# Expert tiles taken in pairs: 28 units of 256 rows with a feature-major first product, 15 single tiles, and one-hots in blocks of two

## The chip, the cores and the metric

One Trainium2 chip, of which the program uses a single core. The metric is the device time of one launch in microseconds (us). Float32 data; TensorE products that need more than one pass of precision split an operand into a rounded part ("hi", type fp32r) and what is left of it ("lo").

## The reference

Two batches of 2048 tokens of width 256 (4096 rows in all) pass through four residual blocks: a banded attention, a mixture of experts, a linear attention, and the same mixture of experts again (same weights). The mixture is

```python
logits = x @ Wg + bg                              # 8 experts
vals, idx = top_k(softmax(logits / 5.0), 2)       # 2 experts per token
gates = mask / (sum(mask) + 1e-9)
h = gelu(x @ W1[e] + b1[e])                       # 256 -> 512, erf form
y = sum_e gates[e] * (h @ W2[e] + b2[e])          # 512 -> 256
```

where x is the layer-normed input and y is added to the residual. Only the two chosen experts of a token have a gate that isn't zero, so 8192 (token, expert) pairs are to be computed.

## The kernel before

Five programs follow each other, each a block that all engines enter and leave together: `attention`, `mixture(1)`, `linear_attention`, `mixture(2)`; the two mixtures are the same code and `mixture(2)` has one more stage in front (`mixture_rows`), which the change leaves alone. A mixture has two stages that matter here.

`mixture_slots` sorts the pairs. VectorE finds the two best experts of each token, their gates, how many tokens each expert has and at which of its 128-row tiles each pair comes to lie (71 tiles, `SLOT_TILES`: the 64 that the pairs fill exactly, and 7 more because each expert begins a tile of its own). Then the list is inverted on TensorE: in four quarters of 16 pair columns, VectorE makes the one-hots `in_tile` (which tile), `in_place` (which row of it) and their product with the token tile's number (`of_pair`, whose second half ScalarE makes), and TensorE multiplies them, 64 matmuls of 128x144 (line 1081). In SBUF the pair column is the innermost dimension, so TensorE, which reads one column a time, steps over 16 bf16 values (32 bytes) from element to element. The result, `idx`, is the list of rows to gather, and `expert` and `order` are two lists that go by tile. Beside it SyncE loads the low parts of the weights (four transfers of 2 MB), b2 (1 MB) and b1 (2 MB: all 128 partitions get the same 8 x 512 values); the stage ends when all have landed.

`mixture_experts` does the work, written out for the 71 tiles, with all engines synchronised by counting semaphores:

- GpSimd (POOL) gathers the 128 rows of a tile from DRAM by an indirect DMA (`gather`, line 1128; ring of 8 buffers `xg`) and adds the finished rows to the output by another indirect DMA (`add`, line 1135). Its order is: 8 gathers, then for each tile s gather(s+8), add(s). gather(s+8) waits until tile s is gated (`f_ys`).
- SyncE holds the adds apart (`free`, lines 1150 to 1160). Two adds may touch the same row if they belong to different experts, so add(s) may start when add(s-2) and all before it have landed, and, if the expert has changed between s-1 and s (read from `order`), also add(s-1). Adds 1 and 2 always wait for the one ahead of them.
- TensorE: `product` of tile s with W1 (6 matmuls of 512 columns: two chunks of 128 rows of x, for hi x hi, hi x lo, lo x hi; the tokens are the stationary operand and the weights move), `turn` of tile s+1 (2 transposes), `product` of tile s-1 with W2 (12 matmuls of 256 columns), and 4 transposes of the biased hidden rows (line 1281).
- ScalarE rounds x (`round_slots`), applies Gelu twice to the 512 hidden values (once rounded, once not) and multiplies by the gate (line 1192). VectorE adds b1 (line 1219), b2 (line 1227) and makes the low parts (lines 1206 and 1233).

## Time and profile before

| | us |
|---|---|
| median of 3 runs (1037.99 to 1042.03) | 1039.29 |
| the profiled execution | 1038.19 |
| its span, first to last instruction | 1036.4 |
| TensorE busy | 883.0 (85%) |
| VectorE busy | 620.4 (60%) |
| GpSimd busy | 498.1 (48%) |
| ScalarE busy | 437.4 (42%) |
| first mixture: sorting from 207.6, first gather 243.6, last add issued 504.2 | |
| second mixture: sorting from 733.1, first gather 768.0, last add issued 1027.6 | |

In the slices of the page TensorE shows a nine in nearly all of the two expert stages, and its granted clock is full there but for their first slice; in the sorting ahead of them it is half. A busy share says nothing about who waits for whom: GpSimd's row is lower than TensorE's, yet an indirect DMA's duration counts only the issue, and gaps of 0.3 us between its instructions count as idle.

### The profile page before, as it was taken

The page shows a single profiled execution, that of the slowest core. Times are in us where ns is not written, and L with a number is a line of the kernel's source. Part 1 is how long each engine was busy: PE and PEld are TensorE (multiplying, and loading weights), DVE is VectorE, ACT ScalarE, POOL GpSimd, SP SyncE. Part 2 cuts the span into 40 slices and gives each one's busy share as a digit, 9 for nine tenths or more (in the row PEclk, how much of TensorE's full clock was granted, in tenths as well). Part 3 has the DMA queues.
Part 4 walks back from the last instruction along what each step waited for, and adds up shares of the span by engine and source line. Part 5 has one row for each costly group of instructions (what it writes and reads, how often), then busy time and mean ns, then how long its engine had stood idle before and what let it go on. Part 6 is the DMA issues. An engine that isn't in the chain of part 4 may idle for free. (4 is left out here: it accounts for less than half of the span.)

```text
span 1036.4 us, 20439 instructions
## 1 busy us (share of the span) xinstructions
PE 883.0 (85%) x5496; PEld 764.2 (74%) x5496; DVE 620.4 (60%) x1667; ACT 437.4 (42%) x859; POOL 498.1 (48%) x335
## 2 busy tenths in 40 slices
PE   4899997447999999999269996968379999999994
PEld 4788997324999899999257776954149999999994
DVE  7886764473555565555177765863635655565552
ACT  2445553222555555555123332314315555555552
POOL 1457654003777777786221110000025777777873
PEclk9899998555999999999769998989659999999997
DMA  9544453194444444454350000238943444444443
GB/s 308 201 164 163 144 194 111 61 337 156 68 74 77 80 79 77 76 81 64 73 153 21 0 0 1 82 121 264 317 187 64 74 78 77 80 76 77 81 72 36
DMA packets 85008, 115.26 MB, mean 111 GB/s; under 512 B 15344, under 2 KB 71280, under 8 KB 84400
## 3 DMA queue, kind: packets, MB, share of 16 engines
q0 software_dynamic: 27264, 37.82, 22.5%
q1 hardware_dynamic: 54976, 74.38, 21.0%
q10 hardware_dynamic: 2672, 1.85, 0.7%
q8 instruction: 51, 0.84, 0.3%
q14 instruction: 45, 0.37, 0.1%
HBM read 66.81 MB, written 47.22 MB: 110 GB/s over the span
## 5 line engine op out<-in xcount | busy, mean ns | idle before, releaser
L1128 POOL DMA_INDIRECT m_xg<-row_table,m_idx x142 | 159.2, 1121 | 275.1 <-POOLq L903 154.2
L1233 DVE TENSOR_TENSOR m_ht_lo<-m_ht,m_ht_hi 128x512 fp32r<-128x512 f32 x142 | 98.4, 693 | 148.5 <-ACT m_ht L1185 148.5
L1184 ACT ACTIVATE m_ht_hi<-bank 128x512 fp32r<-128x512 f32 x142 | 85.1, 599 | 208.0 <-PE bank L1281 207.9
L1135 POOL DMA_INDIRECT sum<-m_y_sc,m_idx x71 | 115.1, 1621 | 41.5 <-SPq L1157 20.5
L1135 POOL DMA_INDIRECT out_x<-m_y_sc,m_idx x71 | 113.5, 1599 | 41.7 <-SPq L1157 22.4
L243 PE MATMUL bank<-w_hi,m_xt_hi 128*128 x284 | 102.7, 443 | 1.1 <-ACT m_xt_hi L1171 1.1
L243 PE MATMUL bank<-w_hi,m_ht_hi 128*128 x568 | 102.0, 302 | 1.5 <-ACT m_ht_hi L1184 1.5
L1219 DVE TENSOR_TENSOR m_h<-bank,m_b 128x512 f32<-128x512 f32 x142 | 97.1, 684 | 5.7 <-PE bank L248 5.7
L1227 DVE TENSOR_TENSOR m_y<-bank,m_b 128x256 f32<-128x256 f32 x142 | 60.3, 425 | 58.2 <-PE bank L248 58.2
L248 PE MATMUL bank<-w_hi,m_ht_lo 128*128 x568 | 90.6, 281 | 0.0
L248 PE MATMUL bank<-w_hi,m_xt_lo 128*128 x284 | 90.3, 399 | 0.0
L245 PE MATMUL bank<-m_w_lo,m_ht_hi 128*128 x568 | 90.0, 280 | 0.0
L245 PE MATMUL bank<-m_w_lo,m_xt_hi 128*128 x284 | 90.0, 398 | 0.0
L1281 PE MATMUL bank<-cst,m_h 128*128 128x128 f32 x568 | 86.1, 274 | 1.1 <-DVE m_h L1219 1.0
L1185 ACT ACTIVATE m_ht<-bank 128x512 f32<-128x512 f32 x142 | 84.1, 593 | 0.0
L243 PEld LDWEIGHTS bank<-w_hi,m_ht_hi 128*128 128x128 f32 x568 | 76.6, 190 | 2.1 <-issue 1.9
L248 PEld LDWEIGHTS bank<-w_hi,m_ht_lo 128*128 128x128 f32 x568 | 76.8, 188 | 0.2
L245 PEld LDWEIGHTS bank<-m_w_lo,m_ht_hi 128*128 128x128 f32 x568 | 76.9, 188 | 0.0
L1171 ACT ACTIVATE m_xt_hi<-bank 128x256 fp32r<-128x256 f32 x142 | 54.7, 385 | 52.1 <-PE bank L1247 33.6
L1192 ACT ACTIVATE m_y_sc<-m_y,m_xg 128x256 f32<-128x256 f32 x142 | 72.4, 510 | 3.8 <-DVE m_y L1227 3.8
L1281 PEld LDWEIGHTS bank<-cst,m_h 128*128 128x128 f32 x568 | 65.4, 141 | 3.0 <-DVE m_h L1219 1.9
L1206 DVE TENSOR_TENSOR m_xt_lo<-bank,m_xt_hi 128x256 fp32r<-128x256 f32 x142 | 59.0, 415 | 11.6 <-ACT m_xt_hi L1171 11.5
(202 smaller groups left out, 1679.2 us busy)
## 6 DMA issues: line engine op xcount, KB each, us to landing
m_w_lo<-w_low SPq DMA_DIRECT2D x8, 2048.0 KB, 12.1
a_stage<-in_w SPq DMA_DIRECT2D x16, 512.0 KB, 4.1
w_low<-a_stage SPq DMA_DIRECT2D x16, 512.0 KB, 2.9
a_x_sb<-in_x SPq DMA_DIRECT2D x8, 512.0 KB, 9.9
sum<-a_x_sb SPq DMA_DIRECT2D x8, 512.0 KB, 2.9
row_table<-a_rows_sb SPq DMA_DIRECT2D x8, 512.0 KB, 3.7
m_b<-in_b SPq DMA_DIRECT2D x2, 2048.0 KB, 13.0
b_x_sb<-sum SPq DMA_DIRECT2D x8, 512.0 KB, 4.0
```

The source lines that it names most:

```text
L243: pe.matmul(to, hi(k), w_hi(k), start=(k == 0), stop=False)
L245: pe.matmul(to, hi(k), w_lo(k), start=False, stop=False)
L248: mm = pe.matmul(to, lo(k), w_hi(k), start=False, stop=(k == chunks - 1))
L1128: pool.indirect_dma_start(xg[s % RING][:, :], None, table, bass.IndirectOffsetOnAxis(idx[:, s:s + 1], 0)).then_inc(s_g[s % RING], 16)
L1135: pool.indirect_dma_start(total, bass.IndirectOffsetOnAxis(idx[:, s:s + 1], 0), y_sc[s % RING][:, :], None, compute_op=ALU.add).then_inc(s ...
L1184: act.activation(ht_hi[:, :, :], in_bank, ACT.Gelu).then_inc(f_ghi, 1)
L1185: act.activation(ht[:, :, :], in_bank, ACT.Gelu).then_inc(f_gelu, 1)
L1192: act.activation(y_sc[q][:, :], y_sb[:, :], ACT.Copy, scale=xg[q][:, ds(e + D, 1)]).then_inc(f_ys, 1)
L1219: dve.tensor_tensor(h_sb[:, :], bank[1][:, :], b1_sb[:, ds(now, 1), :].rearrange("p a n -> p (a n)"), ALU.add).then_inc(f_hb, 1)
L1227: dve.tensor_tensor(y_sb[:, :], bank[3][:, 0:D], b2_sb[:, ds(before, 1), :].rearrange("p a n -> p (a n)"), ALU.add).then_inc(f_yb, 1)
L1233: dve.tensor_tensor(ht_lo[:, :, :], ht[:, :, :], ht_hi[:, :, :].bitcast(F32), ALU.subtract).then_inc(f_glo, 1)
L1281: mm = pe.transpose(bank[2][:, k * P:(k + 1) * P], h_sb[:, k * P:(k + 1) * P], ident)
```

## The change

b1 is loaded as columns (a feature on each partition, 16 KB), since the hidden rows now come out with the feature on the partition. The host hands it over in that layout.

The tiles are renumbered: each expert's tiles are taken two by two as "windows", all windows of all experts first (28 of them, tiles 0 to 55), then the 15 tiles that are left as singles (tiles 56 to 70). An expert has round(count/256) windows (a half rounds down); where these are more than 28 in all, the last experts' are cut off and their tiles become singles.

A window is one unit: 4 transposes for two gathered tiles, a first product that takes the weights as the stationary operand and the 256 tokens as the moving one (4 blocks of 128 features x 6 matmuls of 256 columns), no transposes of the hidden rows, two second products one behind the other, and one instruction for b2 over both. The stationary operand can't be addressed by a register here, so VectorE copies the high part of the unit's W1 (128x1024) and ScalarE the low part into `w1_now`, two units ahead. A single keeps its token-major first product, and gets a copy by ScalarE of the hidden rows out of PSUM, the 4 transposes, and the bias after them. The output ring goes from 8 to 6 buffers. Gathers, adds and the rule of `free` stay per tile. GpSimd's and SyncE's programs are not changed otherwise.

The one-hots are stored in blocks of two pair columns ([8, n, 2] in place of [n, 16]); TensorE then steps over 4 bytes. `places` is written by 8 ScalarE instructions in place of 1.

```diff
+OUT_RING = 6
+WIN = (TOKENS * TOPK // P - EXPERTS) // 2
+UNITS = SLOT_TILES - WIN
...
-                places = sb(f"m{n}_places", [P, P, PART], BF16, c=c2)
+                places = sb(f"m{n}_places", [P, PART // 2, P, 2], BF16, c=c2)
...
+                sp.dma_start(b1_cols_sb[:, :, :], b1_cols).then_inc(s_bias, 16)
                 sp.dma_start(b2_sb[:, :, :], b2.partition_broadcast(P)).then_inc(s_bias, 16)
                 sp.wait_ge(s_gates, 1)
                 sp.dma_start(table[0:TOKENS, D:ROW].rearrange("(t p) n -> p t n", p=P), gates[:, :, :]).then_inc(s_gout, 16)
-                sp.dma_start(b1_sb[:, :, :], b1.partition_broadcast(P)).then_inc(s_bias, 16)
...
+                steps.chain(dve.tensor_scalar(need[:, 1, 1:EXPERTS + 1], count[:, :], 0.5 / P, -0.25 / P, ALU.mult, ALU.add))
...
+                steps.chain(dve.tensor_scalar(wins[:, :], wins[:, :], float(WIN), None, ALU.min))
+                steps.did(dve.tensor_tensor(jump[:, :], wins[:, 0:EXPERTS], wins[:, 1:EXPERTS + 1], ALU.add))
...
+                steps.did(dve.tensor_scalar(jump[:, :], jump[:, :], 2.0 * WIN, float(P), ALU.add, ALU.mult))
+                steps.chain(dve.scalar_tensor_tensor(tmp[:, :, :], pos[:, :, :], 0.5 / P,
+                                                     wins[:, 1:EXPERTS + 1].unsqueeze(1).to_broadcast([P, TILES, EXPERTS]),
+                                                     ALU.mult, ALU.is_ge))
+                steps.chain(dve.tensor_tensor(tmp[:, :, :], tmp[:, :, :], jump[:, :].unsqueeze(1).to_broadcast([P, TILES, EXPERTS]),
+                                              ALU.mult))
+                steps.chain(dve.tensor_tensor(pos[:, :, :], pos[:, :, :], tmp[:, :, :], ALU.add))
...
-                        mm = pe.matmul(bank[3][:, 0:2 * NS1], in_place[:, q % 2, :, a],
-                                       of_pair[:, q % 2, :, :, a].rearrange("p v n -> p (v n)"),
+                        mm = pe.matmul(bank[3][:, 0:2 * NS1], in_place[:, q % 2, a // 2, :, a % 2],
+                                       of_pair[:, q % 2, :, a // 2, :, a % 2],
...
+            def first(u):
+                return 2 * u if u < WIN else u + WIN
...
+            # ScalarE, per unit
+                def low_of_window(u):
+                    e = load(act, u)
+                    if u >= 2:
+                        act.wait_ge(f_h, 2 * (u - 1))
+                    to, of = take_w1(u, 1, e)
+                    act.activation(to, of, ACT.Copy).then_inc(f_w1[1], 1)
...
+                for u in range(UNITS + 1):
+                    if u >= 1:
+                        e = load(act, u - 1)
+                    if u < WIN:
+                        gelu_half(u, 0)
+                    elif u < UNITS:
+                        copy_hidden(u)
+                    if u < UNITS - 1:
+                        round_rows(u + 1)
+                    if u < WIN:
+                        gelu_half(u, 1)
+                    if u < WIN - 2:
+                        low_of_window(u + 2)
+                    if u >= 1:
+                        gate(u - 1, e)
+                    if WIN <= u < UNITS:
+                        gelu_single(u)
...
+            # VectorE, per unit
+                def high_of_window(u):
+                    e = load(dve, u)
+                    if u >= 2:
+                        dve.wait_ge(f_h, 2 * (u - 1))
+                    to, of = take_w1(u, 0, e)
+                    dve.tensor_copy(to, of).then_inc(f_w1[0], 1)
...
+                for u in range(UNITS + 1):
+                    if u < WIN:
+                        bias_half(u, 0, now)
+                        bias_half(u, 1, now)
+                    if u < WIN - 2:
+                        high_of_window(u + 2)
+                    if u < UNITS - 1:
+                        left(u + 1)
+                    if u < WIN:
+                        for h in range(2):
+                            gelu_left(u, slice(h * HC // 2, (h + 1) * HC // 2), 2 * P, 2 * u + h + 1, 1)
+                    if u >= 1:
+                        bias_out(u - 1, earlier)
+                    if WIN <= u < UNITS:
+                        bias_single(u, now)
+                        gelu_left(u, slice(0, HC), P, 2 * u + 2, 2)
...
+            # TensorE, per unit
+                    for m in range(HC):
+                        if u >= 1 and m % 2 == 0:
+                            pe.wait_ge(f_hb, 2 * (u - 1) + m // 2 + 1)
+                        to = bank[1 + m // 2][:, (m % 2) * 2 * P:(m % 2 + 1) * 2 * P]
+                        cols = slice(m * P, (m + 1) * P)
+                        for k in range(KC):
+                            pe.matmul(to, w1_now[:, u % 2, 0, k, cols], hi[:, k, :], start=(k == 0), stop=False)
+                        for k in range(KC):
+                            pe.matmul(to, w1_now[:, u % 2, 1, k, cols], hi[:, k, :], start=False, stop=False)
+                        if m == 0:
+                            pe.wait_ge(f_xlo, u + 1)
+                        for k in range(KC):
+                            mm = pe.matmul(to, w1_now[:, u % 2, 0, k, cols], lo[:, k, :], start=False, stop=(k == KC - 1))
+                        if m % 2:
+                            mm.then_inc(f_h, 1)
...
+                for u in range(UNITS + 1):
+                    if u < WIN:
+                        hidden_window(u)
+                    elif u < UNITS:
+                        hidden_single(u, now)
+                    if u < UNITS - 1:
+                        turn(u + 1)
+                    if u >= 1:
+                        out_of(u - 1, earlier)
...
+                    if WIN <= u < UNITS:
+                        turn_hidden(u)
```

(The three lines beginning with "# ScalarE", "# VectorE" and "# TensorE" are labels of this page.)

## Rows read from the trace of the kernel before

**Rows 1.** Timeline, TensorE inside the first mixture: start, us, engine, line, what

```profile
301.93 0.71 PE L243 MATMUL bank<-w_hi,m_xt_hi 128*128 x2
...
303.42 0.38 PE L1247 MATMUL bank<-cst,m_xg 128*128 128x128 f32 x2
...
303.55 0.72 PE L243 MATMUL bank<-w_hi,m_ht_hi 128*128 x4
...
305.06 0.60 PE L1281 MATMUL bank<-cst,m_h 128*128 128x128 f32 x4
...
305.41 0.71 PE L243 MATMUL bank<-w_hi,m_xt_hi 128*128 x2
```

**Rows 2.** Timeline, GpSimd alone, first mixture, adds 24, 25 and 26

```profile
346.61 1.59 POOL L1135 DMA_INDIRECT sum<-m_y_sc,m_idx  x1 [0.30 <-issue]
348.51 0.99 POOL L1128 DMA_INDIRECT m_xg<-row_table,m_idx  x1 [0.30 <-issue]
349.80 1.59 POOL L1135 DMA_INDIRECT sum<-m_y_sc,m_idx  x1 [0.30 <-issue]
...
354.38 1.59 POOL L1135 DMA_INDIRECT sum<-m_y_sc,m_idx  x1 [1.69 <-SPq L1157]
```

**Rows 3.** Timeline, GpSimd alone: first gather, add 0 and add 63, first mixture

```profile
243.63 1.15 POOL L1128 DMA_INDIRECT m_xg<-row_table,m_idx  x1 [68.75 <-issue]
...
260.01 1.62 POOL L1135 DMA_INDIRECT sum<-m_y_sc,m_idx  x1 [0.30 <-issue]
...
484.37 1.57 POOL L1135 DMA_INDIRECT sum<-m_y_sc,m_idx  x1 [3.16 <-SPq L1157]
```

**Rows 4.** The same three in the second mixture

```profile
767.96 1.02 POOL L1128 DMA_INDIRECT m_xg<-row_table,m_idx  x1 [154.17 <-POOLq L903]
...
783.52 1.63 POOL L1135 DMA_INDIRECT out_x<-m_y_sc,m_idx  x1 [0.30 <-issue]
...
1007.39 1.57 POOL L1135 DMA_INDIRECT out_x<-m_y_sc,m_idx  x1 [3.02 <-SPq L1157]
```

**Rows 5.** Groups by line: shapes, count, busy us, mean ns, idle before

```profile
L1184 ACT ACTIVATE m_ht_hi<-bank 128x512 fp32r<-128x512 f32 x142 | 85.1, 599 | 208.0 <-PE bank L1281 207.9
...
L392 ACT ACTIVATE w_hi<-a_stage 128x1024 fp32r<-128x1024 f32 x16 | 16.7, 1052 | 0.0
```

**Rows 6.** Table by stretch: busy us (instructions) per engine, granted clock, DMA share, GB/s

```profile
249.00:251.00 2.00, 2.00 (x7) 1.38 (x5) 0.00 (x0) 0.00 (x0) 1.70 (x2) 0.50 0.43 123
```

**Rows 7.** Timeline of the first sorting stage

```profile
210.03 0.37 PE L1073 MATMUL bank<-m_hot,m_cb 128*128 128x256 bf16 x1 [3.01 <-DVE m_hot L993]
...
210.20 0.63 PE L1074 MATMUL bank<-m_hot,m_cb 128*128 128x256 bf16 x1
...
216.94 0.42 DVE L1025 SCALAR_TENSOR_TENSOR m_start<-m_tiles_up_to,m_start 128x256 f32<-128x256 f32 x1
...
220.58 0.76 DVE L1044 TENSOR_TENSOR m_in_tile<-m_places,m_slot_tile 128x1152 bf16<-128x1152 bf16 x1
...
223.06 0.75 DVE L1044 TENSOR_TENSOR m_in_tile<-m_places,m_slot_tile 128x1152 bf16<-128x1152 bf16 x1
...
223.24 17.30 PE L1081 MATMUL bank<-m_of_pair,m_in_place 128*128 128x144 bf16 x64 [9.73 <-DVE m_of_pair L1049]
...
234.50 0.75 DVE L1052 TENSOR_TENSOR m_tile_e<-m_tiles_up_to,cst 128x576 f32<-128x576 f32 x1
...
241.18 0.23 DVE L1063 SCALAR_TENSOR_TENSOR m_idx<-bank,m_idxf 128x72 uint32<-128x72 f32 x1
```

**Rows 8.** What SyncE's queue waited for, 200 to 250: us, times, longest

```profile
SPq L958 <- DMA m_w_lo<-w_low: 17.0, 1, 17.0
```

**Rows 9.** Table by stretch, end of the first sorting stage

```profile
235.00:240.00 5.00, 5.00 (x20) 2.81 (x19) 1.58 (x5) 0.00 (x0) 0.00 (x0) 0.50 1.03 410
```

**Rows 10.** One tile's and one line's instructions: ns min/median/max, first and last start

```profile
L1233 DVE TENSOR_TENSOR m_ht_lo<-m_ht,m_ht_hi x142: 691/693/744, 254.1 to 1021.6; 128x512 fp32r<-128x512 f32 x142
...
L482 DVE TENSOR_SCALAR a_rows_sb<-a_x_sb,mean,rs x32: 397/406/2479, 9.4 to 125.6; 128x256 f32<-128x256 f32 x32
```

More of the change, by code:

```diff
@@ L899, in _, with mixture_slots @@
                 turn_logits(GROUPS - 1, 1)
-    def mixture_slots(n, logit, w1_lo, w2_lo, s_low, b1_sb, b2_sb, cb, places, tiles_b, idx, expert, order):
+    def mixture_slots(n, logit, w1_lo, w2_lo, s_low, b1_cols_sb, b2_sb, cb, places, tiles_b, idx, expert, order):
         with ExitStack() as c:
@@ L1024, in _ @@
-                steps.chain(dve.tensor_tensor_scan(upto[:, :], const("ones")[:, 0:EXPERTS + 1], need[:, :], 0.0, ALU.mult, ALU.add))
-                steps.chain(dve.scalar_tensor_tensor(start[:, :, :], upto[:, 0:EXPERTS].unsqueeze(2).to_broadcast([P, EXPERTS, TILES]),
-                                                     float(P), start[:, :, :], ALU.mult, ALU.add))
+                steps.did(dve.tensor_scalar(need[:, 0, 1:EXPERTS + 1], count[:, :], 1.0 / P, 0.5 - 0.5 / P, ALU.mult, ALU.add))
@@ new lines, in _ @@
+                steps.chain(dve.tensor_scalar(need[:, 1, 1:EXPERTS + 1], count[:, :], 0.5 / P, -0.25 / P, ALU.mult, ALU.add))
+                steps.chain(dve.tensor_scalar(need[:, :, 1:EXPERTS + 1], need[:, :, 1:EXPERTS + 1], WHOLE, None, ALU.add))
+                steps.chain(dve.tensor_scalar(need[:, :, 1:EXPERTS + 1], need[:, :, 1:EXPERTS + 1], WHOLE, None, ALU.subtract))
+                steps.did(dve.tensor_tensor_scan(wins[:, :], const("ones")[:, 0:EXPERTS + 1], need[:, 1, :], 0.0, ALU.mult, ALU.add))
@@ new lines, in _ @@
+                steps.chain(dve.tensor_tensor_scan(upto[:, :], const("ones")[:, 0:EXPERTS + 1], need[:, 0, :], 0.0, ALU.mult, ALU.add))
+                steps.chain(dve.tensor_scalar(wins[:, :], wins[:, :], float(WIN), None, ALU.min))
+                steps.did(dve.tensor_tensor(jump[:, :], wins[:, 0:EXPERTS], wins[:, 1:EXPERTS + 1], ALU.add))
+                steps.chain(dve.scalar_tensor_tensor(start[:, :, :], wins[:, 0:EXPERTS].unsqueeze(2).to_broadcast([P, EXPERTS, TILES]),
+                                                     2.0 * P, start[:, :, :], ALU.mult, ALU.add))
@@ new lines, in _ @@
+                low_of_window(0)
+                low_of_window(1)
+                round_rows(0)
+                for u in range(UNITS + 1):
[15 more added lines that the diff above has]
+                        gelu_single(u)
@@ new lines, in gelu_left, with bias_out @@
+                def gelu_left(u, cs, width, last, count):
+                    dve.wait_ge(f_gelu, last)
+                    if u >= 2:
+                        dve.wait_ge(f_y, u - 1)
+                    dve.tensor_tensor(ht_lo[:, u % 2, cs, 0:width], ht[:, cs, 0:width], ht_hi[:, u % 2, cs, 0:width].bitcast(F32),
+                                      ALU.subtract).then_inc(f_glo, count)
+                def bias_out(u, e):
+                    dve.wait_ge(f_y, u + 1)
+                    if u >= 1:
+                        dve.wait_ge(f_ys, first(u))
+                    m = len(tiles(u))
+                    b2_m = b2_sb[:, ds(e, 1), :].to_broadcast([P, m, D]) if m > 1 else b2_sb[:, ds(e, 1), :]
+                    dve.tensor_tensor(y_sb[:, 0:m, :], bank[3][:, 0:m * D].rearrange("p (t n) -> p t n", t=m), b2_m,
+                                      ALU.add).then_inc(f_yb, 1)
@@ L1284, in _, with turn @@
-                step.now = step.before = None
-                turn(0, 0, 1)
-                over_slots(pe, step)
+                def turn(u):
+                    if u >= 1:
+                        pe.wait_ge(f_xlo, u)
+                    to = chunked(bank[0], u)
+                    for j, s in enumerate(tiles(u)):
+                        pe.wait_ge(s_g[s % RING], 16 * (s // RING + 1))
+                        for k in range(KC):
+                            mm = pe.transpose(to[:, k, j * P:(j + 1) * P], xg[s % RING][:, k * P:(k + 1) * P], ident)
+                    mm.then_inc(f_xt, 1)
```

284 lines of the change are left out of this document (151 added, 133 removed).

## The prediction

> **What bounds the kernel now.** The page's slices show TensorE full in the two expert stages, so the first view is the timeline of TensorE inside one of them. One tile takes from 301.93 to 305.41, 3.48 us, without a gap: 1.49 for the 6 matmuls of 512 columns, 0.13 for two transposes, 1.51 for the 12 of 256, 0.35 for the four transposes of the hidden rows [rows 1]. So a column costs the same at 256 as at 512 columns, and TensorE sets the pace. The second view is GpSimd's timeline in the same stage, because it is the nearest other limit. Where GpSimd has been held up and is catching up, it never waits for data: gather 0.99, gap 0.30, add 1.59, gap 0.30, so 3.19 us from add to add (346.61 to 349.80) [rows 2]. That is its floor, only 0.29 below TensorE's pace. The next add comes 4.58 later, after a wait of 1.69 on SyncE: the expert has changed and the add ahead must land first [rows 2]. Adds with such a distance tell how many tiles each expert has: in the first mixture they are numbers 9, 19, 26, 35, 41, 50, 63 and 68 (68 begins the unused tiles), in the second 7, 16, 24, 32, 38, 48, 63 and 68; rows 2 show number 26, rows 3 and 4 number 63. Third view: the timeline of the sorting stage and SyncE's waits, for what ends it.
>
> **The sorting stage.** TensorE needs 17.30 us for 64 matmuls of 144 columns, 0.27 each, at half clock [rows 7]. The pair above them prices the step: 256 columns read in sequence last 0.37, read 16 bytes apart 0.63, so 1.0 ns more a column; 144 x 1.0 ns = 0.15, which leaves 0.12 for unspread reading. With 4-byte steps I take 0.13 each (bounds 0.12 and 0.27): 2.1 us a quarter in place of 4.3. Next late is VectorE, 2.48 a quarter (220.58 to 223.06) [rows 7]; its inner run falls from 16 values to 2, and no row shows such a run; I take it as unchanged, with the upper bound twice as long, which would give the whole gain back. Ahead of the quarters VectorE gets three more 128x256 operations (0.42 each by row 216.94, with the gap 0.45) and some seven tiny ones, 2.1 us together. Then: 220.6 + 2.1 + 4 x 2.48 = 232.6; the list of experts (2.2 after 234.50 before, now some 0.4 more) ends at 235.2, with TensorE's last quarter beside it, and the last three operations (0.8) give idx at 236.0, where it is 241.4 now (241.18 + 0.23). The eight writes of `places` run on ScalarE, idle there, and end about 6 us before they are needed. In the first mixture idx isn't last: SyncE waits 17.0 us from its last issue at 225.3 for the low weights, to 242.3 [rows 8], with the DMA engines full at 410 GB/s [rows 9]. b1's 2 MB at that rate are 5.1 us, so landing moves to 237.2. The stage shrinks by 5.1 in the first mixture and by 5.4 in the second, where the loads end before idx.
>
> **The pace of a window.** TensorE loses 8 transposes of hidden rows (0.70 for two tiles) and nothing else: 24 matmuls of 256 columns in place of 12 of 512 are 3.0 us either way by rows 1. A window is 3.0 + 0.26 + 3.0, about 6.2 (6.1 if a gap at a phase's start goes), 3.1 a tile. ScalarE has four Gelus of the present size (0.60 each), the rounding of 512, two gates, and the copy of 1024 (1.05 by L392) [rows 5], below 5 us. VectorE has five passes of 512 (0.69 each) and a bias for two tiles of the same size, so 4.2, and the copy of 128x1024; no row shows a copy between SBUF tiles on it, so it lies between half of the per-element rate of the 512-element operation (0.7) and the full one (1.2) [rows 10]. I take 0.7, so 4.9. Both are hidden below 6.2. By the order of the programs the chain hidden, bias, Gelu, low part, second product, bias, gate is spread over two units, and none of its waits ends last in my working: the low part of x is there about 0.7 before TensorE asks for it, the rest earlier. The bound moves to GpSimd: 3.19 a tile, 6.38 a window, for 0.29 a tile gained at most.
>
> **What the renumbering adds there.** An expert with n tiles now has floor(n/2) windows, cut off at 28. First mixture: 4, 5, 3, 4, 3, 4, 5, 0 windows and 1, 0, 1, 1, 0, 1, 3, 5 singles. The expert changes at tiles 8, 18, 24, 32, 38, 46, 56, then 57, 58, 59, 60, 63 and 68. Second: 3, 4, 4, 4, 3, 5, 5, 0 windows; changes at 6, 14, 22, 30, 36, 46, 56, then 57, 58, 63 and 68. Each makes the distance 4.58 in place of 3.19. Add 0 to add 56: two of 4.65 at the start, 47 of 3.19, 7 of 4.58, 191.3 us. To add 63: first mixture 4 x 4.58 + 2 x 3.19 + 4.6 = 29.3, together 220.6; now it is 224.4 (260.01 to 484.37) [rows 3], so 3.7 less. Second: 2 x 4.58 + 4 x 3.19 + 4.6 = 26.5, together 217.8; now 223.9 [rows 4], 6.0 less. Adds 63 to 70 are held by landings in both kernels and stay. A single costs TensorE some 3.7 (3.48 and waits of about 0.2 for a longer chain), 52 for the last 14; GpSimd needs 47 to 49 for them and has a head start to lose of two or three tiles, so I put it at nothing, at most 3.
>
> **The filling.** First gather to add 0 is 16.4 us now (15.6 in the second) [rows 3, 4]. A window has to wait for a second gather (1.3) and puts twice the work of two first products and one second ahead of the first gate: 3 x 1.5, once more 1.5 because the clock is at half [rows 6], less the transposes and waits for them (2.2). So 5.1 more (bounds 3.5 and 7), in each mixture. Nothing covers it, for GpSimd is the bound from add 0 on.
>
> **The sum.** First mixture: -5.1 + 5.1 - 3.7 = -3.7. Second: -5.4 + 5.1 - 6.0 = -6.3. Together -10.0 on 1038.19, the profiled execution's time (1.8 of it outside its span): 1028.2. The median of the runs is 1.1 above that execution, so 1029.3. Its own range, with the bounds of the filling, the sorting and the singles: 1022 to 1036.
>
> **Rivals.** (1) *The copy holds GpSimd up.* 56 copies are added on VectorE beside a GpSimd that now has no slack. For: two such engines do stop each other here, for one 0.41 us operation of VectorE takes 2.48 while GpSimd works on tensors in the attention [rows 10]. Against: VectorE's 142 operations m_ht_lo, both operands in SBUF, run beside the indirect DMAs and last 691 to 744 ns, undisturbed [rows 10]. But these are two-operand ones, and GpSimd's side wasn't at its floor. The price: GpSimd is issuing 81% of the time (2.58 of 3.19), so the copy falls on an issue; stopped for half of 0.7 us, 56 x 0.35 = 20: 1049. For all of it, 39: 1068. It decides from 0.18 us a window on (10.0 / 56).
> The Trainium skill (SBUF — State Buffer, Who interferes with whom) has this as a rule: a one-operand float32 copy within SBUF can take both of VectorE's port pairs and shuts GpSimd out, its descriptor writing too, while a two-operand operation doesn't. The undisturbed m_ht_lo agrees with its second half; no row here shows its first.
> (2) *A window takes as long as two tiles now*, 6.95, since a wait that I hold hidden isn't (VectorE's queue is the one to suspect: copy, low parts and both biases in one order). Then GpSimd catches its change-overs up as it does now, and what is left is the filling (+10.2) less the sorting (-10.5), with up to 6 for the five and three more change-overs among the singles: 1036 to 1045, 1040.
> (3) *GpSimd's floor isn't one*, and TensorE's 6.2 holds: 0.09 a tile less over 110 tiles, and a shorter filling: 1018. Against: in every catch-up the distance is 3.19.
> (4) *The one-hots gain nothing*, because a run of two halves VectorE's rate: idx comes later than now, and 10 us go: 1039. That is in the range too.
>
> **Chances.** Forecast 0.45, rival 1 0.30, rival 2 0.13, rival 4 0.05, rival 3 0.07. Rival 1 speaks for slower in nearly all of its width (0.27), rivals 2 and 4 are mostly no change; a tenth of the forecast's width lies above 1034. What measurement can tell from no change is about 0.5%, 5.2 us. Faster 0.50, within 0.5% 0.20, slower 0.30. The predicted time is 1029.3; to hold eight in ten the range goes from 1020 to 1053, which leaves out the upper part of rival 1 and most of rival 3.
>
> **What would show it.** Right: adds 3.2 apart among the windows, with idle gaps of 0.3 on GpSimd and TensorE waiting for gathers; 4.6 at the listed change-overs; first gather to add 0 near 21; line of the one-hot matmuls below 10 us of busy time for 64; idx near 236. Wrong: indirect DMAs longer than 0.99 and 1.59 whenever VectorE's copy runs (rival 1); adds in pairs 6.9 apart and no wait of TensorE for gathers (rival 2); VectorE's quarter above 4 us (rival 4).

## The result, and the profile after

The changed kernel takes 1050.55 us (median of 10 runs, 1048.66 to 1055.4) where the kernel before, on the same chip, takes 1041.69 (10 runs): a ratio of 1.0092, 95% interval 1.0072 to 1.0112. It is slower; the forecast was 1029.3. The profiled execution took 1048.66, its span is 1046.9.

The quickest way to see where the time went is to read five moments of each mixture off GpSimd's timeline: the first gather and adds 0, 56, 63 and 70. These are the rows that answer to [rows 3, 4]:

```profile
237.14 1.15 POOL L1171 DMA_INDIRECT m_xg<-row_table,m_idx  x1 [62.84 <-issue]
...
259.42 1.68 POOL L1178 DMA_INDIRECT sum<-m_y_sc,m_idx  x1 [0.30 <-issue]
...
455.55 1.59 POOL L1178 DMA_INDIRECT sum<-m_y_sc,m_idx  x1 [1.82 <-ACT m_y_sc L1257]
...
485.51 1.57 POOL L1178 DMA_INDIRECT sum<-m_y_sc,m_idx  x1 [2.81 <-ACT m_y_sc L1257]
...
507.19 1.55 POOL L1178 DMA_INDIRECT sum<-m_y_sc,m_idx  x1 [2.03 <-ACT m_y_sc L1257]
...
765.81 1.02 POOL L1171 DMA_INDIRECT m_xg<-row_table,m_idx  x1 [148.97 <-POOLq L908]
...
787.71 1.70 POOL L1178 DMA_INDIRECT out_x<-m_y_sc,m_idx  x1 [0.30 <-issue]
...
984.17 1.59 POOL L1178 DMA_INDIRECT out_x<-m_y_sc,m_idx  x1 [1.76 <-SPq L1200]
...
1010.77 1.57 POOL L1178 DMA_INDIRECT out_x<-m_y_sc,m_idx  x1 [3.01 <-SPq L1200]
...
1037.84 1.55 POOL L1178 DMA_INDIRECT out_x<-m_y_sc,m_idx  x1 [2.56 <-ACT m_y_sc L1257]
```

Each column below is a distance between two such moments; the last column counts the two mixtures' "ahead of it" together as against the kernel before (first mixture: the first gather itself; second: from add 70 of the first to the first gather). The other kernels are those of the experiments.

| us, first / second mixture | first gather to add 0 | add 0 to 56 | 56 to 63 | 63 to 70 | ahead of it, change |
|---|---|---|---|---|---|
| before | 16.4 / 15.6 | 198.8 / 198.4 | 25.6 / 25.4 | 19.8 / 20.2 | 0 |
| forecast | 21.5 / 20.7 | 191.3 / 191.3 | 29.3 / 26.5 | as before | -10.5 |
| after | 22.3 / 21.9 | 196.1 / 196.5 | 30.0 / 26.6 | 21.7 / 27.1 | -11.7 |
| psum_gelu | 21.9 / 21.3 | 194.5 / 195.6 | 29.4 / 26.7 | 22.3 / 26.2 | -9.1 |
| no_copy | 23.2 / 21.0 | 192.4 / 194.0 | 29.5 / 25.5 | 22.4 / 28.2 | -10.4 |
| less_pe | 22.3 / 21.4 | 200.3 / 200.7 | 29.9 / 27.5 | 21.6 / 23.8 | -13.0 |
| copy_act_psum | 21.2 / 20.9 | 192.1 / 192.2 | 29.6 / 26.5 | 23.4 / 26.1 | -10.0 |
| late_out | 23.3 / 22.3 | 198.3 / 199.3 | 29.7 / 26.8 | 20.5 / 20.3 | -14.3 |
| before_psum | 16.2 / 15.6 | 195.2 / 195.4 | 25.9 / 25.6 | 20.9 / 21.1 | +2.9 |
| sort_alone | 16.0 / 15.6 | 201.7 / 201.9 | 25.5 / 25.4 | 20.4 / 19.8 | -3.9 |
| deferred | 18.8 / 16.0 | 198.2 / 201.6 | 25.3 / 25.4 | 20.1 / 20.7 | -17.9 |
| all_fixed | 21.5 / 22.0 | 192.9 / 192.6 | 30.0 / 26.5 | 20.8 / 22.6 | -13.1 |
| deferred_psum | 19.0 / 15.6 | 195.1 / 195.0 | 25.3 / 25.5 | 21.3 / 22.6 | -16.2 |

Against the kernel before: -11.7 ahead of the stages, +12.2 filling, -4.6 for adds 0 to 56, +5.5 for 56 to 63, +8.8 for 63 to 70. Together +10.2, and the two profiled executions are 10.5 apart. Against the forecast: windows +10.0, last singles +8.8, filling +2.0, sorting -1.2, 56 to 63 +0.8. So there are two misses to explain, the windows and the last singles. (The last column shows how far a single profile can be trusted: psum_gelu, no_copy, less_pe, copy_act_psum, late_out and all_fixed have the sorting code of the changed kernel and differ by up to 2.7 from it there.)

The sorting stage went nearly as worked out. These are rows that answer to [rows 7], and what SyncE's queue waited for [rows 8]:

```profile
224.51 0.75 DVE L1069 TENSOR_TENSOR m_in_tile<-m_places,m_slot_tile 128x1152 bf16<-128x1152 bf16 x1
224.69 2.08 PE L1110 MATMUL bank<-m_of_pair,m_in_place 128*128 128x144 bf16 x16 [11.69 <-DVE m_of_pair L1074]
...
226.98 0.75 DVE L1069 TENSOR_TENSOR m_in_tile<-m_places,m_slot_tile 128x1152 bf16<-128x1152 bf16 x1
...
235.01 0.23 DVE L1092 SCALAR_TENSOR_TENSOR m_idx<-bank,m_idxf 128x72 uint32<-128x72 f32 x1
```

```profile
SPq L966 <- DMA m_w_lo<-w_low: 11.8, 1, 11.8
```

16 matmuls take 2.08, 0.13 each, and VectorE's quarter is 2.47, unchanged by the short inner run. Counted from the stage's first write of `m_hot`, which leaves out what the unchanged stages ahead of it took, the list is there 5.7 earlier in both mixtures, and the first gather starts 6.0 and 5.7 earlier.

In the windows the three views to put side by side are VectorE and GpSimd in one timeline, the totals of GpSimd's lines, and TensorE's waits. First the timeline, from 403 to 409:

```profile
404.69 0.69 DVE L1313 CAST m_w_of_window<-w_hi 128x1024 fp32r x1
404.92 1.33 POOL L1171 DMA_INDIRECT m_xg<-row_table,m_idx  x1 [0.30 <-issue]
405.88 0.69 DVE L1286 TENSOR_TENSOR m_xt_lo<-bank,m_xt_hi 128x512 fp32r<-128x512 f32 x1 [0.50 <-ACT m_xt_hi L1214]
406.49 1.28 DVE L1320 TENSOR_TENSOR m_ht_lo<-m_ht,m_ht_hi 128x512 fp32r<-128x512 f32 x2
406.55 2.08 POOL L1178 DMA_INDIRECT sum<-m_y_sc,m_idx  x1 [0.30 <-issue]
408.25 0.69 DVE L1330 TENSOR_TENSOR m_y<-bank,m_b 128x512 f32<-128x512 f32 x1 [0.48 <-PE bank L252]
408.94 0.99 POOL L1171 DMA_INDIRECT m_xg<-row_table,m_idx  x1 [0.30 <-issue]
```

The gather at 404.92 finds the copy under way with 0.46 to go and takes 1.33 in place of 0.99, 0.34 more. The add at 406.55 finds the first of two m_ht_lo with 0.62 to go and takes 2.08 in place of 1.59, 0.49 more. The gather at 408.94 starts beside m_y, which reads a bank, and takes 0.99. Both times the indirect DMA is longer by what the instruction on VectorE had left, less 0.12 or 0.13. I call this a hold. The second m_ht_lo, just behind the first, adds nothing.

The copy holds a DMA in a second way, at its end:

```profile
389.98 1.36 POOL L1171 DMA_INDIRECT m_xg<-row_table,m_idx  x1 [0.30 <-issue]
390.52 0.69 DVE L1313 CAST m_w_of_window<-w_hi 128x1024 fp32r x1 [0.43 <-issue]
```

This gather starts beside m_h, which reads a bank. The copy begins 0.54 later and ends at 391.21, and the gather, due at 390.97, ends at 391.34, 0.12 or 0.13 behind the copy. In the changed kernel 31 indirect DMAs are longer in this way, each ending 0.12 (gather) or 0.08 to 0.09 (add) behind a copy that began after them; that is 4.9 us, against 2.1 us in 9 DMAs that found a copy running at their start. m_ht_lo doesn't do it: of the kernel before's indirect DMAs, 27 end while an m_ht_lo is running that began after them, with nothing to hold their start, and none is longer by more than 0.01.

The kernel before has it too. The next two fences are the timeline of VectorE and GpSimd and the line totals of GpSimd in the kernel before; the two behind them are the same in before_psum (below), where m_ht_lo takes one operand from PSUM:

```profile
275.53 0.69 DVE L1233 TENSOR_TENSOR m_ht_lo<-m_ht,m_ht_hi 128x512 fp32r<-128x512 f32 x1 [1.02 <-ACT m_ht L1185]
275.82 1.86 POOL L1135 DMA_INDIRECT sum<-m_y_sc,m_idx  x1 [0.30 <-issue]
```

```profile
L1128 POOL DMA_INDIRECT m_xg<-row_table,m_idx x142 | 159.2, 1121 | 275.1 <-POOLq L903 154.2 <-issue 105.9 <-ACT m_y_sc L1192 14.4
L1135 POOL DMA_INDIRECT sum<-m_y_sc,m_idx x71 | 115.1, 1621 | 41.5 <-SPq L1157 20.5 <-issue 17.2 <-ACT m_y_sc L1192 2.4
L1135 POOL DMA_INDIRECT out_x<-m_y_sc,m_idx x71 | 113.5, 1599 | 41.7 <-SPq L1157 22.4 <-issue 17.2 <-SPq L1160 1.5
```

```profile
275.52 0.69 DVE L1233 TENSOR_TENSOR m_ht_lo<-bank,m_ht_hi 128x512 fp32r<-128x512 f32 x1 [1.02 <-ACT bank L1185]
275.65 1.59 POOL L1135 DMA_INDIRECT sum<-m_y_sc,m_idx  x1 [0.30 <-issue]
```

```profile
L1128 POOL DMA_INDIRECT m_xg<-row_table,m_idx x142 | 140.1, 987 | 293.5 <-POOLq L903 156.1 <-issue 90.9 <-ACT m_y_sc L1192 45.7
L1135 POOL DMA_INDIRECT out_x<-m_y_sc,m_idx x71 | 112.6, 1585 | 42.7 <-SPq L1157 19.9 <-issue 16.9 <-ACT m_y_sc L1192 4.3
L1135 POOL DMA_INDIRECT sum<-m_y_sc,m_idx x71 | 112.6, 1585 | 42.8 <-SPq L1157 18.6 <-issue 17.2 <-ACT m_y_sc L1192 5.6
```

In the kernel before the add starts with 0.40 of m_ht_lo left and takes 1.86; in before_psum it starts with 0.56 left and takes 1.59. The line totals say the same of the whole run: the mean of a gather falls from 1121 ns to 987. All indirect DMAs of the kernel before together are 22.5 us longer than in before_psum. The 84 gathers and adds of the kernel before that found m_ht_lo running are longer by its rest within 0.03 us in all but two; the 56 that found m_h, m_xt_lo or m_y running, which read a bank and take 0.41 to 0.69, aren't longer by more than 0.02.

The holds also explain why the kernel before looked bound by TensorE. Of its first mixture's 56 distances between adds 0 and 56, 22 are 3.45 to 3.51, TensorE's 3.48, and only 19 are GpSimd's 3.19. In a stretch of the former GpSimd waits for nothing; its gather is held each time for the 0.3 that it had to spare. In before_psum GpSimd goes on 3.19 apart after each change of expert (32 of 56) until it has caught up and has to wait for a gated tile. One gather of each, the kernel before first:

```profile
314.06 1.26 POOL L1128 DMA_INDIRECT m_xg<-row_table,m_idx  x1 [0.30 <-issue]
```

```profile
314.48 0.99 POOL L1128 DMA_INDIRECT m_xg<-row_table,m_idx  x1 [0.66 <-ACT m_y_sc L1192]
```

The totals after the change, and with the holds taken away (copy_act_psum):

```profile
L1171 POOL DMA_INDIRECT m_xg<-row_table,m_idx x142 | 146.4, 1031 | 275.7 <-POOLq L908 149.0 <-issue 98.2 <-ACT m_y_sc L1257 28.3
L1178 POOL DMA_INDIRECT sum<-m_y_sc,m_idx x71 | 115.7, 1630 | 50.4 <-SPq L1200 24.1 <-ACT m_y_sc L1257 15.0 <-issue 11.3
L1178 POOL DMA_INDIRECT out_x<-m_y_sc,m_idx x71 | 114.7, 1616 | 54.0 <-SPq L1200 21.2 <-ACT m_y_sc L1257 16.9 <-issue 15.9
```

```profile
L1170 POOL DMA_INDIRECT m_xg<-row_table,m_idx x142 | 140.2, 987 | 274.4 <-POOLq L908 150.2 <-issue 99.0 <-ACT m_y_sc L1257 24.0
L1177 POOL DMA_INDIRECT out_x<-m_y_sc,m_idx x71 | 112.6, 1585 | 54.0 <-SPq L1199 19.7 <-ACT m_y_sc L1257 17.6 <-issue 16.6
L1177 POOL DMA_INDIRECT sum<-m_y_sc,m_idx x71 | 112.5, 1585 | 54.0 <-SPq L1199 22.5 <-ACT m_y_sc L1257 17.4 <-issue 14.1
```

That is 376.8 against 365.3: 11.5 us of holds, 10.4 of them between adds 0 and 56. In that stretch GpSimd's account closes: 56 x 3.182 = 178.2 for issues and gaps, 12.5 of waits for landings at the start and at the changes of expert, 5.2 of holds, 0.4 of rest, 196.3 (mean of the two mixtures). In the kernel before the holds of this stretch were 9.5 a mixture, so the change lowered them; the forecast had none. TensorE, meanwhile, waits 38 us for gathers (11 before, both over the whole run).

The last singles of the second mixture come at the pace of their own chain. Timeline of one of them:

```profile
1023.35 0.63 PE L1407 MATMUL bank<-cst,m_h 128*128 128x128 f32 x4
...
1024.13 0.69 DVE L1304 TENSOR_TENSOR m_h<-bank,m_b_cols 128x512 f32<-128x512 f32 x1 [0.23 <-PE bank L1407]
...
1024.94 0.63 ACT L1232 ACTIVATE m_ht_hi<-m_h 128x512 fp32r<-128x512 f32 x1 [0.39 <-DVE m_h L1304]
...
1025.47 0.61 ACT L1234 ACTIVATE m_ht<-m_h 128x512 f32<-128x512 f32 x1
1025.70 0.74 PE L247 MATMUL bank<-w_hi,m_ht_hi 128*128 x4
...
1026.17 0.69 DVE L1320 TENSOR_TENSOR m_ht_lo<-m_ht,m_ht_hi 128x512 fp32r<-128x512 f32 x1 [1.35 <-ACT m_ht L1234]
...
1026.92 0.73 PE L252 MATMUL bank<-w_hi,m_ht_lo 128*128 x4
...
1027.92 0.63 PE L1407 MATMUL bank<-cst,m_h 128*128 128x128 f32 x4 [0.27 <-issue]
```

Transposes, bias, two Gelus one behind the other, low part, last third of the second product, next transposes: each starts when the one ahead has ended, and the whole is 4.3 to 4.6 us. VectorE's biases m_y are 4.32 or 4.33 apart in nine of the last fifteen distances.

### The profile page after: what moved, and what is told of

It reads as the page before. It is cut to its first block and busy times, and to the rows that moved or that the text cites. A ratio compares the mean times of both kernels' runs of the same rounds, so it can differ in the third digit from the quotient of the medians.

```text
span 1046.9 us, 19695 instructions
## 1 busy us (share of the span) xinstructions
PE 855.6 (82%) x5720; PEld 762.5 (73%) x5720; DVE 658.6 (63%) x1635; ACT 504.1 (48%) x903; POOL 487.4 (47%) x335
## 3 DMA queue, kind: packets, MB, share of 16 engines
q0 software_dynamic: 27264, 37.82, 22.4%
## 5 line engine op out<-in xcount | busy, mean ns | idle before, releaser
L1171 POOL DMA_INDIRECT m_xg<-row_table,m_idx x142 | 146.4, 1031 | 275.7 <-POOLq L908 149.0
L1178 POOL DMA_INDIRECT out_x<-m_y_sc,m_idx x71 | 114.7, 1616 | 54.0 <-SPq L1200 21.2
L1296 DVE TENSOR_TENSOR m_h<-bank,m_b_cols 128x512 f32<-128x512 f32 x112 | 77.4, 691 | 86.7 <-PE bank L1387 86.7
L1381 PE MATMUL bank<-m_xt_hi,m_w_of_window 128*128 128x256 f32 x448 | 92.3, 288 | 2.7 <-ACT m_xt_hi L1214 2.7
L247 PEld LDWEIGHTS bank<-w_hi,m_ht_hi 128*128 128x128 f32 x568 | 82.0, 194 | 14.7 <-issue 14.1
L1387 PE MATMUL bank<-m_xt_lo,m_w_of_window 128*128 128x256 f32 x448 | 91.5, 286 | 0.8 <-DVE m_xt_lo L1286 0.8
L1383 PE MATMUL bank<-m_xt_hi,m_w_of_window 128*128 128x256 f32 x448 | 91.3, 286 | 0.0
L1222 ACT ACTIVATE m_ht_hi<-m_h 128x512 fp32r<-128x512 f32 x112 | 70.3, 628 | 32.8 <-DVE m_h L1296 32.8
L1366 PE MATMUL bank<-cst,m_xg 128*128 128x128 f32 x284 | 54.1, 284 | 38.4 <-DMA m_xg<-row_table,m_idx 37.6
L1330 DVE TENSOR_TENSOR m_y<-bank,m_b 128x512 f32<-128x512 f32 (+1 forms) x86 | 51.3, 597 | 42.6 <-PE bank L252 42.5
L1381 PEld LDWEIGHTS bank<-m_xt_hi,m_w_of_window 128*128 128x128 f32 x448 | 71.2, 196 | 4.0 <-ACT m_xt_hi L1214 4.0
L1387 PEld LDWEIGHTS bank<-m_xt_lo,m_w_of_window 128*128 128x128 f32 x448 | 70.9, 194 | 1.2 <-DVE m_xt_lo L1286 1.2
L1366 PEld LDWEIGHTS bank<-cst,m_xg 128*128 128x128 f32 x284 | 33.8, 142 | 51.6 <-DMA m_xg<-row_table,m_idx 47.7
L1383 PEld LDWEIGHTS bank<-m_xt_hi,m_w_of_window 128*128 128x128 f32 x448 | 71.0, 195 | 0.0
```

Source lines behind the costliest of these rows:

```text
L247: pe.matmul(to, hi(k), w_hi(k), start=(k == 0), stop=False)
L1171: pool.indirect_dma_start(xg[s % RING][:, :], None, table, bass.IndirectOffsetOnAxis(idx[:, s:s + 1], 0)).then_inc(s_g[s % RING], 16)
L1178: pool.indirect_dma_start(total, bass.IndirectOffsetOnAxis(idx[:, s:s + 1], 0), y_sc[s % OUT_RING][:, :], None, compute_op=ALU.add).then_i ...
L1222: act.activation(ht_hi[:, u % 2, cs, :], of_half(h_sb, h), ACT.Gelu).then_inc(f_ghi, 1)
L1296: dve.tensor_tensor(of_half(h_sb, h), bank[1 + h][:, :].rearrange("p (c n) -> p c n", c=HC // 2), b1_h, ALU.add).then_inc(f_hb, 1)
L1366: mm = pe.transpose(to[:, k, j * P:(j + 1) * P], xg[s % RING][:, k * P:(k + 1) * P], ident)
```

## The experiments

Each was run beside the kernel before on the same chip; times are medians. The runs are in three groups, of different chips, and the kernel before has medians of 1041.54 (sort_alone, psum_gelu, no_copy, less_pe), 1041.00 (copy_act_psum, late_out, before_psum, deferred) and 1042.91 (all_fixed, deferred_psum); differences between kernels of different groups are good to 1 or 2 us. All stretches are in the table above, each from one profiled execution.

**One part alone: sort_alone.** The kernel before, with `places`, `in_tile`, `in_place` and `of_pair` stored in blocks of two as in the change.

> The kernel before with the one-hots in blocks of two and nothing else of the change (old numbering, b1 still 2 MB). My theory: TensorE's 17.3 us of one-hot matmuls fall to 8 and VectorE's 4 x 2.48 set the quarters, so the list of rows is there about 7.9 us earlier in each mixture. In the first the loads of b1 and of the low weights still end at 242.3, so nothing is gained there; in the second the loads end before, so 7.9 is gained: 1034 where the kernel before has 1041.7. Rival (the gain of the sorting is given back later, since what follows is held by something else): the first gather of the second mixture comes 7.9 earlier but the time stays within 2 us of the kernel before.

Measured: 1037.56, ratio 0.9951 (0.9927 to 0.9975); 4.0 gained, not 7.9, and neither theory (1034) nor rival (within 2 us) has it. The list comes early, as expected (7.9 in both mixtures from the stage's start), but in both mixtures the loads end last:

```profile
232.25 0.23 DVE L1067 SCALAR_TENSOR_TENSOR m_idx<-bank,m_idxf 128x72 uint32<-128x72 f32 x1
243.05 1.15 POOL L1132 DMA_INDIRECT m_xg<-row_table,m_idx  x1 [68.81 <-issue]
...
761.65 0.23 DVE L1067 SCALAR_TENSOR_TENSOR m_idx<-bank,m_idxf 128x72 uint32<-128x72 f32 x1
767.21 1.02 POOL L1132 DMA_INDIRECT m_xg<-row_table,m_idx  x1 [151.10 <-POOLq L903]
```

So the first gather comes 3.3 earlier in the second mixture and hardly earlier in the first. In the change neither part alone would have gained what both did in the first mixture: with b1's load at 2 MB SyncE's wait ends at 241.8 here, and with the old one-hots the list would have been there only at 241.4. In the profiled execution, 1040.43 and the slowest of the eight, adds 0 to 56 also take 3.0 and 3.5 longer than in the kernel before, with holds of 11.8 a mixture in place of 9.5, by the same code.

**The holds: psum_gelu and no_copy.** The changed kernel, with

```diff
-                    act.activation(ht[:, cs, :], of_half(h_sb, h), ACT.Gelu).then_inc(f_gelu, 1)
+                    act.activation(bank[4 + h][:, :].rearrange("p (c n) -> p c n", c=HC // 2), of_half(h_sb, h), ACT.Gelu).then_inc(f_gelu, 1)
```

(psum_gelu; the single's in the same way), or without `high_of_window(u + 2)` in VectorE's loop (no_copy, where TensorE then waits for the first two copies only).

> The changed kernel with the exact Gelu (ht) written to PSUM, so that VectorE's low part (m_ht_lo) has one operand in PSUM. Theory A (any VectorE instruction with all its data in SBUF holds an indirect DMA of GpSimd back until it ends; that is 10.4 us over both mixtures' windows, about half by m_ht_lo and half by the copy of w1): the stretch of adds and gathers beside m_ht_lo goes, and the time falls by about 5, from 1050.6 to 1045.6. Theory B (only the one-operand copy holds GpSimd): the stretch stays and the time doesn't move, 1050.6. Theory C (the loop gather, landing, unit, gate, next gather through the ring of 8 sets the pace, and the stretches lie in waits anyway): stretch goes, time doesn't move.

> The changed kernel without VectorE's copy of w1 from the third window on; the windows then use the high part that the first two windows brought (left out: the right weights). Theory A: the part of the stretch that the copies cause goes, about 5: 1045.6. Theory B: all of the stretch goes, about 10: 1040. Theory C: VectorE has 0.7 us a window less to do but the pace is the loop's, so the time doesn't move by more than 1.

Measured: psum_gelu 1046.69, ratio 1.0041 (1.0024 to 1.0057), 3.9 less than the changed kernel; no_copy 1042.30, ratio 1.0007 (0.9996 to 1.0019), 8.2 less, where 5 were expected. Theory A is right in that each takes away a part. In psum_gelu no indirect DMA that finds m_ht_lo running is longer any more, and those that meet the copy still are (7.0 us in all). That the instruction found running holds the DMA until it ends isn't the whole rule for the copy: 6.4 of the 7.0 are 39 DMAs held at their end by a copy that began 0.20 to 1.22 after them. In no_copy 2.2 us of holds are left. Its gain is larger than the copy's own holds, since those by m_ht_lo fell as well, from 4.7 to 2.0: with the copy gone, m_ht_lo falls elsewhere against the DMAs.

**TensorE's work: less_pe.**

```diff
-                        for k in range(KC):
-                            pe.matmul(to, w1_now[:, u % 2, 1, k, cols], hi[:, k, :], start=False, stop=False)
```

> The changed kernel without the pass of the low weights in the windows' first product: 8 of 24 matmuls fewer, 0.96 us a window, 54 us of TensorE's work in all (left out: x_hi times w1_lo in the windows). GpSimd is the bound between adds 0 and 56 (my theory): the adds stay 3.2 to 3.3 apart, only the filling of each mixture becomes shorter, by 1 to 2 us: about 1047. Rival (a window is as long as TensorE and its chain make it): 30 to 54 us faster, 1000 to 1020.

Measured: 1054.94 (4 runs, ratio 1.0133, 1.0110 to 1.0155), 4.4 slower than the changed kernel with 54 us less work on TensorE. The rival (a window is as long as TensorE makes it) is out. My 1047 was wrong too. Adds 0 to 56 take 200.3 and 200.7: holds are 7.0 and 7.4 there (5.2 in the changed kernel), waits for landings 14.7 and 14.8 (12.5). Table by stretch, as in [rows 6], for the changed kernel and then for less_pe:

```profile
260.00:300.00 40.00, 38.03 (x305) 37.45 (x304) 27.09 (x42) 26.31 (x47) 29.05 (x23) 0.96 0.46 76
300.00:350.00 50.00, 46.62 (x379) 44.70 (x378) 33.68 (x52) 34.20 (x60) 38.48 (x30) 1.00 0.48 77
```

```profile
260.00:300.00 40.00, 31.73 (x226) 30.63 (x226) 23.86 (x36) 22.98 (x40) 28.43 (x22) 0.87 0.45 71
300.00:350.00 50.00, 41.91 (x319) 40.46 (x318) 34.65 (x52) 34.09 (x60) 38.58 (x29) 0.93 0.47 77
```

Where TensorE was left idle its granted clock is lower, 0.87 and 0.93 of full speed. Adds 0 to 56 cost 8.3 more in both mixtures together, and the last singles of the second 3.3 less. Whether the holds and landings grew by the clock or by another phase of VectorE against GpSimd wasn't separated.

**Both holds away, with all the work done: copy_act_psum.** psum_gelu, and `low_of_window` copies both parts of w1, so that VectorE copies nothing.

> The changed kernel with the exact Gelu in PSUM and both copies of w1 made by ScalarE (the right weights, nothing left out). Theory A (indirect DMAs are held by VectorE's instructions whose data lie in SBUF alone, and by nothing of ScalarE's): no instruction of VectorE is left that holds, the sum of the stretches falls from 12.1 to below 1.5, adds 0 to 56 take 178.2 + 12.5 of waits for landings + 0.4 = 191 in place of 196.3, and the time is 1040 (two times 5.2 less). Rival (ScalarE becomes the bound: with a second copy of 1.05 it has some 6.4 us of work in a window of 6.4): stretches gone, but the adds aren't closer together: 1046 or more.

Measured: 1040.02, ratio 0.9978 (0.9962 to 0.9993); expected 1040. Between adds 0 and 56 every gather is 0.99 and every add 1.59, but for add 0 (1.62). ScalarE is busy 41.1 of 50 us and doesn't bind.

**The chain of the singles: late_out.**

```diff
-                    if u >= 1:
-                        out_of(u - 1, earlier)
+                    if 1 <= u <= WIN:
+                        out_of(u - 1, earlier)
+                    elif u >= WIN + 2:
+                        out_of(u - 2, load(pe, u - 2))
```

and the same for the gate and b2.

> The changed kernel with the second product of a single one unit later (behind the next single's first product), so that its chain hidden rows, copy, transposes, bias, Gelu, Gelu, low part has a unit more. Theory (the last singles of the second mixture are 4.3 us apart because of this chain, not because of TensorE's work of 3.5): they come 3.6 apart, adds 63 to 70 of the second mixture take 22 in place of 27.1, the first mixture's 1 less: 1044.5. Rival (the unit that is added at the end costs what the pace gains, or another wait is as long): 1049 to 1052.

Measured: 1042.69, ratio 1.0018 (0.9998 to 1.0039), 7.9 less than the changed kernel; expected 1044.5. m_y of the last singles are 3.9 apart in place of 4.32 (said 3.6), and adds 63 to 70 take 20.5 and 20.3, nearly as in the kernel before: 1.2 and 6.8 less. The profiled execution, 1044.49, gains only 4.2, since its adds 0 to 56 take 5.0 longer in both mixtures together, with holds of 7.5 a mixture.

**The kernel before without holds: before_psum.**

```diff
-            ht = sb(f"m{n}_ht", [P, HC, P], c=c)
+            ht = bank[4][:, :].rearrange("p (c n) -> p c n", c=HC)
```

> The kernel before with its exact Gelu in PSUM, nothing else. Its adds 0 to 56 take 198.7 where TensorE (VectorE's b2 every 3.475) would need 194.6; GpSimd's own sum is 178.2 + 10.1 for landings + 9.7 of stretch + 0.6 = 198.6. Theory A (GpSimd held by m_ht_lo was the limit of the kernel before, too): the stretch goes, TensorE becomes the bound, 4 less in each mixture, and up to 2 more after the late changes of expert: 1030 to 1034. Rival (the kernel before is bound by TensorE, as the prediction read it, and its stretches cost nothing): 1041 to 1042.

Measured: 1033.68, ratio 0.992 (0.9896 to 0.9945), 7.3 less. Adds 0 to 56 take 195.2 and 195.4, which is TensorE's 56 x 3.48. The kernel before was held by GpSimd, not by TensorE as the prediction read it. Adds 63 to 70 take 1 longer in each mixture, so a little came back.

**Towards a better version: deferred, all_fixed, deferred_psum.** deferred is sort_alone with the waits of SyncE for b1 and for W2's low part moved: VectorE waits ahead of its first bias, TensorE ahead of the first second product.

> sort_alone with the loads of b1 and of the low part of W2 waited for where they are first used (VectorE ahead of the first bias, TensorE ahead of the first second product) and not at the end of the sorting. Theory (in sort_alone the list is there at 232.5 and 761.9 and the first gathers start at 243.1 and 767.2 because of these loads alone): first gathers near 233.8 and 5 earlier in the second, so 17 less than the kernel before: 1024 to 1026. Rival (the gathers then compete with the loads, or the low part of W2 is late for its first use): only 5 to 8 less than the kernel before, with a longer filling.

> The changed kernel with both mends: exact Gelu in PSUM, both copies of w1 by ScalarE, and the second product of a single one unit later. If the two costs are separate (theory), their gains add: 1050.6 - 10.5 - 7.9 = 1032, with adds 0 to 56 in 192 and adds 63 to 70 of the second mixture in 20 to 21. Rival (they overlap, since adds that come earlier at 63 only wait longer for landings behind it): 1036 to 1039.

> The kernel before with one-hots in blocks of two, the late waits for b1 and the low part of W2, and the exact Gelu in PSUM: no windows. Theory: GpSimd has no stretch and keeps up with TensorE, 7.4 less than deferred as before_psum had 7.3 less than the kernel before: 1019.3. Rival (the gathers that start beside the loads leave GpSimd's adds behind TensorE anyway, which hides part): 1022 to 1024.

```profile
232.83 1.14 POOL L1131 DMA_INDIRECT m_xg<-row_table,m_idx  x1 [59.24 <-issue]
...
751.88 1.02 POOL L1131 DMA_INDIRECT m_xg<-row_table,m_idx  x1 [147.04 <-POOLq L904]
```

Measured: deferred 1026.67 (0.9858, 0.9834 to 0.9882), near the theory's 1024 to 1026. Its first gathers are at 232.8 and, counted from add 70 of the first mixture, 7.1 earlier than before; in the first the filling is 18.8 in place of 16.4, since the first gather, with the DMA engines full until 240, lands later: its transposes start 5.9 after it in place of 3.1. all_fixed 1034.67 (0.9928, 0.9903 to 0.9953), between the theory's 1032 and the rival's 1036: of the 18.4 that the two mends have alone, 15.9 remain. deferred_psum 1021.00 (0.9788, 0.976 to 0.9817), between 1019.3 and 1022: 2.1% faster than the kernel before, without a window in it.

## Why the prediction was wrong, step by step

**The sorting stage: right, but for the size of b1's load.** 0.13 a matmul, 2.47 a quarter, list at 235.24 (said 236.0). The first gather came 6.5 earlier where 5.1 was said: SyncE's wait ended at 235.9 and not 237.2. Of the difference 0.5 is that the stage began earlier; from its first load to its last landing it is 28.8 in place of 34.8, so b1's load had cost some 6.0, not the 5.1 of 2 MB at 410 GB/s. The second gave 5.7 from the stage's start (said 5.4); the 5.2 counted from add 70 mixes in the stages between, which differ by up to 3.5 from one profile to another.

**TensorE's window: right.** 6.15 us where nothing is waited for (256.24 to 262.39). The changes of expert were at the listed tiles, with distances of 4.6 to 5.0 where 4.58 was said.

**GpSimd's floor: the first step that failed.** "gather 0.99, gap 0.30, add 1.59, gap 0.30" [rows 2] is the floor of an undisturbed pair, and I multiplied it by 47 as if it were the mean. The holds add 5.2 in each mixture: 10.4 of the 20.5 by which the profiled execution missed its forecast (1048.66 against 1028.2). The stretch of rows 2 is one where m_ht_lo starts behind the start of each gather (345.32 against 345.31, 348.79 against 348.51). That is the phase without a hold. The line total, mean 1121 for a gather, showed that it wasn't the rule. copy_act_psum gives back 10.5.

**"TensorE sets the pace": the same mistake once more.** TensorE's rows without a gap [rows 1] showed that TensorE was busy, not that the adds kept up with it; nor did adds 3.48 apart show it, for a held gather makes them so. Adds 0 to 56 took 198.8 where 56 x 3.48 is 194.9, and before_psum is 7.3 faster at the same TensorE work.

**Rival 1: the right mechanism, a wrong exclusion and a wrong size.** I held m_ht_lo to be harmless since its own duration is undisturbed (691 to 744 [rows 10]). But it holds too; who is held has to be looked at, GpSimd's rows. Priced at 20 for the copy alone, the holds of both are 11.5 in all: about 7.0 by the copy, 0.13 for each of 56 where 0.35 was said, and 4.7 by m_ht_lo. A copy costs a DMA only the part that reaches past the DMA's start or past its end (40 DMAs for 56 copies). That rival 1's 1049 lies so near to 1050.55 is luck: the holds are half of the miss, and the last singles and the filling, which it didn't have, are the other half.
The Trainium skill (SBUF — State Buffer, Who interferes with whom) says that a VectorE instruction with two SBUF inputs contends with a GpSimd instruction that reads SBUF. The rows agree if an indirect DMA counts as such a reader at its start, for its list of indices; that it is this read was not tested. Of the two-port modes, which a copy can take, the same section of the Trainium skill says that whoever issues first has the shared ports for the whole instruction. The copy under way at 404.92 agrees, since it held the gather's start. The 31 DMAs held at their end don't, if a DMA's issue is taken as one instruction: they had begun first and still waited for the copy; there the measurement decides. The Trainium skill says there too that ScalarE never waits on another engine and lists no port that it shares, and copy_act_psum agrees: beside its 1.05 us copies gathers are 0.99. The prediction went by another sentence of that section, by which a two-operand instruction doesn't stall a DMA, as it takes only the read side of the shared ports and writing descriptors needs the write side (marked there as inferred). The ends of the DMAs agree, as no m_ht_lo holds one. Their starts don't: by that sentence alone before_psum would have gained nothing. It gained 7.3, and the measurement decides.

**The singles: the second step that failed.** "A single costs TensorE some 3.7 (3.48 and waits of about 0.2 for a longer chain)" was 4.32, the head start didn't cover it, and what was put "at nothing, at most 3" was 8.8, 6.9 of it in the second mixture. There adds 63 to 70, which "are held by landings in both kernels and stay", wait for gated tiles instead. The chain of six steps was counted as a few waits on TensorE, not added up. In the first mixture changes of expert at nearly every tile hide most of it; the second has runs of five tiles of one expert there (58 to 62 and 63 to 67). late_out gives back 7.9 of it between adds 63 and 70.

**The filling: mis-sized.** Said 5.1, measured 5.9 and 6.3. By the two timelines of the first mixture: the first product starts 6.6 after the first gather in place of 4.3, since the second tile's transposes follow the first's by 2.2 (said 1.3); it takes 1.6 more; from its end to the second product it is 1.1 more; the second product takes 1.4 more; and 0.5 comes back from there to add 0. No experiment was made on it.

**The range** of 1020 to 1053 held the time only because it was stretched for rival 1, which had a part of the cause; faster was forecast, and it is slower. Of the 14.6 that the forecast gave for adds 0 to 56, 4.6 came; the filling, the change-overs and the last singles cost 26.5, and 11.7 came ahead of the stages.

## What to carry to other kernels

When an engine's floor is to be multiplied by a count, take the mean of its line as well as its best pair, and ask what explains the difference: here 1121 against 987 ns was worth 7 us in the kernel before, and 1031 against 987, with the adds, 10 in the changed one. An interference must be looked for in the durations of the engine that is held, and an operand moved to PSUM, or the copy moved to ScalarE, removed it at no cost that the times show. A change that speeds up one engine gains only the distance to the next (3.48 to 3.19 a tile here, less waits), and pays its longer filling and its special cases in full. Moving the waits for loads from the end of a stage to where the data is first used was worth more (about 10 us, deferred against sort_alone) than the whole restructuring once mended (0.7%, all_fixed).
